# Edge attributes converted in 17 chunks inside the loop, instead of in three thirds ahead of it

### What is the reference?

```python
h = jax.nn.silu(edge_attr @ W1 + b1)              # (edges, 8) -> (edges, 64)
We = (h @ W2 + b2).reshape(-1, IN_C, OUT_C)       # a 16 x 16 matrix per edge
msg = jnp.einsum('ei,eio->eo', x[src], We)
summed = jax.ops.segment_sum(msg, dst, num_segments=N_NODES)
...                                               # mean, root, layernorm, silu
...                                               # two GIN convolutions, log_softmax, layernorm
```

### What was edited?

The attributes are laid out in 17 chunks, each the edges of three units, 384 columns of 128 partitions. The first chunk is loaded early and split by VectorE alone before the table is built; the others are loaded, split (one cast and subtraction in each of the first two quarters of every third unit, the last cast in the third) and stored during the loop. ScalarE no longer takes part in the split. The constant fills of `stack`, `hid` and `table_rest` stand before VectorE's first wait. The buffers `ea_now` and `ea_part` live in the loop's memory; `guard`, `gin_cols` and `gin_mid` now share memory with it, so the load of `guard` waits for the loop's last value. The load of source rows into the two `src_l` buffers is as before, but the second comes behind the first stack. The diff, cut:

```diff
-EA_CHUNKS = 3
-EA_N = EDGE_N * EDGE_F // P
+EA_UNITS = 3
+EA_CHUNKS = UNITS // EA_UNITS
+EA_E = EDGE_N // EA_CHUNKS
+EA_N = EA_E * EDGE_F // P
 K1 = HIDDEN + 1
 TILE_SLOTS = 8
...
-        ea_part = [split_sb(f"ea_part{k}", [P, EA_N], bf16) for k in range(SPLITS)]
-        ea_left = [[split_sb(f"ea_left{k}{b}", [P, EA_N // EA_CHUNKS], f32) for b in range(2)] for k in range(2)]
-        split.close()
 
         general, general_sb = scope()
...
+        ea_part = [conv_sb(f"ea_part{k}", [P, EA_N], bf16) for k in range(SPLITS)]
         src_hot = [conv_sb(f"src_hot{s}", [P, WHOLE + 1, ONEHOT * P], bf16) for s in range(2)]
         src_h = conv_sb("src_h", [P, UNITS, ONEHOT], f16)
...
             sp.dma_start(src_rows_sb[:, :], src_rows).then_inc(rows_in, 16)
+
+            def load_attributes(c):
+                sp.dma_start(ea_now[:, :], edge_attr_flat[:, EA_N * c:EA_N * c + EA_N]).then_inc(ea_in, 16)
+
+            load_attributes(0)
             sp.wait_ge(x_row_zeroed, 1)
             for dram, row in row_blocks(x_rows, x_row[:, :, :, :].rearrange("p c h f -> p c (h f)")):
                 sp.dma_start(row, dram).then_inc(x_row_in, 16)
...
                 sp.dma_start(dst, src).then_inc(consts_in, 16)
-            n = EA_N // EA_CHUNKS
-            for k in range(EA_CHUNKS):
-                sp.dma_start(ea_flat[:, n * k:n * k + n], edge_attr_flat[:, n * k:n * k + n]).then_inc(ea_in[k], 16)
             late = [(w2_now[:, :, :], w2_flat), (fold_sb[:, :], fold), (vecs_sb[:, :], vecs)]
             for dst, src in late:
...
                 def load_l(u):
-                    s = u % 2
                     if u >= 2:
                         sp.wait_ge(src_hots, u - 1)
-                    sp.dma_start(src_l[s][:, :], l_rows[u:u + 1, BY_DMA * P:].to_broadcast([P, ONEHOT * P])).then_inc(l_in[s], 16)
+                    sp.dma_start(src_l[u % 2][:, :], l_rows[u:u + 1, BY_DMA * P:].to_broadcast([P, ONEHOT * P])).then_inc(l_in[u % 2], 16)
 
                 def load_stack(g):
-                    s = g % 2
+                    s, c = g % 2, STACKED * g // EA_E
+                    at = STACKED * g - EA_E * c
                     if g >= 2:
                         sp.wait_ge(hid_made, 2 * (g - 1))
-                    chunks = {(STACKED * g) % EA_N // n, (STACKED * g + STACKED - 1) % EA_N // n}
-                    for k in sorted(chunks):
-                        sp.wait_ge(ea_stored[k], 16 * SPLITS)
+                    sp.wait_ge(ea_stored, 16 * SPLITS * (c + 1))
                     for r in range(SPLITS):
-                        at = ONES + SPLITS * EDGE_F * r
-                        sp.dma_start(stack[s][at:at + SPLITS * EDGE_F, :],
-                                     ea_parts.rearrange("s k n -> (s k) n")[:, STACKED * g:STACKED * g + STACKED]).then_inc(stack_in[s], 16)
-
-                def store_parts(k):
+                        row = ONES + SPLITS * EDGE_F * r
+                        sp.dma_start(stack[s][row:row + SPLITS * EDGE_F, :],
+                                     ea_parts[c:c + 1, :, :, :].rearrange("c s k n -> (c s k) n")[:, at:at + STACKED]).then_inc(stack_in[s], 16)
+
+                def store_parts(c):
                     for m in range(SPLITS):
-                        sp.wait_ge(ea_split[m], k + 1)
-                        sp.dma_start(ea_parts[m:m + 1, :, :].rearrange("o k (j n) -> (o k j) n", n=EA_N)[:, n * k:n * k + n],
-                                     ea_part[m][:, n * k:n * k + n]).then_inc(ea_stored[k], 16)
-
+                        sp.wait_ge(ea_split[m], c + 1)
+                        sp.dma_start(ea_parts[c:c + 1, m:m + 1, :, :].rearrange("c s k (j n) -> (c s k j) n", n=EA_N),
+                                     ea_part[m][:, :]).then_inc(ea_stored, 16)
+                    if c + 1 < EA_CHUNKS:
+                        load_attributes(c + 1)
+
+                store_parts(0)
                 sp.wait_ge(table_made, 1)
                 for k in range(SPLITS):
                     sp.dma_start(table_rest[REST * k:REST * k + REST, :], table_parts[0:REST, WHOLE, k, :]).then_inc(table_rest_in, 16)
                 sp.wait_ge(l_rows_in, 16)
                 load_l(0)
-                load_l(1)
-                store_parts(0)
                 sp.wait_ge(ones_made, 1)
                 load_stack(0)
+                load_l(1)
                 load_stack(1)
-                for k in range(1, EA_CHUNKS):
-                    store_parts(k)
                 for g in range(2, GROUPS):
                     if g % 2 == 0 and g // 2 + 1 < UNITS:
                         load_l(g // 2 + 1)
+                    if g % (2 * EA_UNITS) == 4 and g // (2 * EA_UNITS) + 1 < EA_CHUNKS:
+                        store_parts(g // (2 * EA_UNITS) + 1)
                     load_stack(g)
                 sp.wait_ge(gathered, 2 * UNITS)
...
                 sp.wait_ge(guard_moved, 16)
+                sp.wait_ge(conv_kept, UNITS)
                 sp.dma_start(guard[:, :], guard_row.rearrange("c n -> (c n)").rearrange("(p n) -> p n", p=GUARDS)).then_inc(guard_moved, 16)
                 sp.wait_ge(x1_made, 1)
...
 
-            def split_attributes(k):
-
-                n = EA_N // EA_CHUNKS
-                at = slice(n * k, n * k + n)
-                act.wait_ge(ea_in[k], 16)
-                for m in range(SPLITS):
-                    if m:
-                        act.wait_ge(ea_rest[m - 1], k + 1)
-                    act.activation(ea_part[m][:, at], ea_left[m - 1][k % 2][:, :] if m else ea_flat[:, at], ACT.Copy).then_inc(ea_split[m], 1)
-
             def silu_now(Q):
                 act.wait_ge(hid_made, Q + 1)
                 if Q >= 3:
@@ -1060,12 +1050,8 @@
                 act.activation(conv_sum[:, u, :], conv_ps, ACT.Copy).then_inc(conv_kept, 1)
 
             def merged():
-                for k in range(EA_CHUNKS):
-                    split_attributes(k)
                 act.wait_ge(ones_made, 1)
                 silu_now(0)
-                for k in range(EA_CHUNKS):
-                    act.wait_ge(ea_stored[k], 16 * SPLITS)
                 act.wait_ge(l_rows_in, 16)
                 act.wait_ge(prepared, 1)
                 signs(0)
...
             dve.memset(one_row[:, :], 1.0)
+            dve.memset(table_rest[:, :], 0.0)
+            for s in range(2):
+                dve.memset(stack[s][0:ONES, :], 1.0)
+            for b in range(3):
+                dve.memset(hid[b][:, :, HIDDEN:], 1.0)
             dve.wait_ge(first_in, 16 * FIRST)
             dve.tensor_tensor(tile_slot[:, :], dst_all_sb[:, :], tile_bases_sb[:, :], ALU.subtract)
             dve.tensor_tensor(side_slot[:, :], dst_all_sb[:, :], side_bases_sb[:, :], ALU.subtract)
@@ -1217,7 +1208,6 @@
                     ins.then_inc(table_steps, 1)
                     dve.wait_ge(table_steps, at["n"])
 
-                dve.memset(table_rest[:, :], 0.0)
                 dve.wait_ge(x_row_in, 16 * 2)
                 step(dve.tensor_copy(parts[0], whole))
...
 
-            def leave_attributes(k):
-
-                n = EA_N // EA_CHUNKS
-                at = slice(n * k, n * k + n)
-                if k >= 2:
-                    dve.wait_ge(ea_split[2], k - 1)
-                dve.wait_ge(ea_split[0], k + 1)
-                dve.tensor_tensor(ea_left[0][k % 2][:, :], ea_flat[:, at], ea_part[0][:, at], ALU.subtract).then_inc(ea_rest[0], 1)
-                dve.wait_ge(ea_split[1], k + 1)
-                dve.wait_ge(ea_rest[0], k + 1)
-                dve.tensor_tensor(ea_left[1][k % 2][:, :], ea_left[0][k % 2][:, :], ea_part[1][:, at], ALU.subtract).then_inc(ea_rest[1], 1)
+            def split_attributes(c, steps):
+
+                for m in steps:
+                    if m == 0:
+                        dve.wait_ge(ea_in, 16 * (c + 1))
+                        if c:
+                            dve.wait_ge(ea_stored, 16 * SPLITS * c)
+                    else:
+                        dve.wait_ge(ea_rest[m - 1], c + 1)
+                    dve.tensor_copy(ea_part[m][:, :], ea_now[:, :]).then_inc(ea_split[m], 1)
+                    if m < SPLITS - 1:
+                        dve.wait_ge(ea_split[m], c + 1)
+                        dve.tensor_tensor(ea_now[:, :], ea_now[:, :], ea_part[m][:, :], ALU.subtract).then_inc(ea_rest[m], 1)
 
             def source_hots(u, chunks):
                 s = u % 2
@@ -1434,19 +1426,13 @@
                 dve.tensor_copy(src_h[:, :, :], src_low[:, :].rearrange("p (u t) -> p u t", t=UNIT)[:, :, BY_DMA:]).then_inc(prepared, 1)
 
             def merged():
+                split_attributes(0, range(SPLITS))
                 build_table()
                 dve.wait_ge(consts_in, 16 * CONSTANTS)
-                for s in range(2):
-                    dve.memset(stack[s][0:ONES, :], 1.0)
-                for b in range(3):
-                    dve.memset(hid[b][:, :, HIDDEN:], 1.0)
```

(31 more changed lines are left out.)

### Where does the old version spend its time?

How to read it: one execution, slowest core, us unless ns; L and a number is a source line. 1 busy time by engine, 2 the same in 40 slices (tenths; PEclk the granted TensorE clock), 3 DMA queues, 4 the chain that set the end, 5 groups by cost and what they waited for, 6 DMA issues and landing times.

```text
span 778.2 us, 32326 instructions
## 1 busy us (share of the span) xinstructions
PE 652.8 (84%) x13129; PEld 579.7 (74%) x13129; DVE 558.0 (72%) x1801; ACT 563.0 (72%) x1565; POOL 418.6 (54%) x412
## 2 busy tenths in 40 slices
PE   0028999999999999999999999999999989198891
PEld 0028888888888888888888888888888875097781
DVE  4856878778777877777787778777777857873233
ACT  0447999999999999999999999999999970101002
POOL 0885677767767766776677767677776300000000
PEclk9977999999999999999999999999999985589795
DMA  9542222222222222222132222222222130100000
GB/s 283 167 152 77 50 62 61 64 47 63 60 61 51 67 59 51 60 59 65 45 66 58 60 51 66 59 52 59 59 67 45 49 78 9 13 4 3 3 4 12
DMA packets 46368, 47.11 MB, mean 61 GB/s; under 512 B 22194, under 2 KB 29617, under 8 KB 45831
## 3 DMA queue, kind: packets, MB, share of 16 engines
q1 hardware_dynamic: 33159, 41.60, 18.4%
q0 software_dynamic: 13056, 3.37, 5.3%
HBM read 39.17 MB, written 5.74 MB: 58 GB/s over the span
## 4 chain that ended last, share of the span: by engine, by line
PE 40%; ACT 40%; DVE 10%; issue 8%; DMA 1%; SPq 1%; ACTq 0%; DVEq 0%
PE bank L724 14%; ACT dense_src L1051 14%; ACT adjacency L1030 9%; ACT z_sb L1042 8%; PE bank L780 7%; PE bank L901 7%; ACT hid_now L1020 5%; PE bank L771 5%; PE bank L740 2%; ACT groups_sb L1056 2%; PE bank L726 2%; DVE conv_to_node L1377 1%; ACT ea_part L1014 1%; DVE ea_left L1253 1%; DMA columns_sb<-in_columns 1%
## 5 line engine op out<-in xcount | busy, mean ns | idle before, releaser
L627 POOL DMA_INDIRECT x_src<-in_x_rows,src_all_sb x408 | 418.4, 1025 | 191.8 <-issue 129.2
L1051 ACT ACTIVATE dense_src<-iota_all,sign_bias 128x128 bf16<-128x128 f16 x816 | 263.3, 417 | 1.5 <-issue 1.5
L724 PE MATMUL bank<-table_parts,src_hot 128*128 128x128 bf16 x3672 | 244.7, 222 | 14.7 <-DVE picked L1283 14.2
L724 PEld LDWEIGHTS bank<-table_parts,src_hot 128*128 128x128 bf16 x3672 | 222.6, 99 | 21.8 <-issue 15.0
L1030 ACT ACTIVATE adjacency<-bank 128x600 fp8e4<-128x600 f32 x204 | 145.9, 715 | 48.0 <-PE bank L780 45.9
L1283 DVE TENSOR_TENSOR picked<-bank,mask 128x512 f32<-128x512 f32 x102 | 70.6, 692 | 121.4 <-issue 78.9
L771 PE MATMUL bank<-x_slot,hid_now 64*65 64x64 f32 x3264 | 142.7, 226 | 16.1 <-ACT z_sb L1042 11.3
L1297 DVE TENSOR_SCALAR dense_key<-iota_all,tile_key 128x150 bf16<-128x150 f16 x816 | 155.4, 262 | 0.0
L771 PEld LDWEIGHTS bank<-x_slot,hid_now 64*65 64x65 f32 x3264 | 117.4, 137 | 31.1 <-issue 25.3
L1042 ACT ACTIVATE z_sb<-bank 65x512 f32<-65x512 f32 x204 | 124.3, 609 | 0.9 <-PE bank L771 0.9
L1265 DVE TENSOR_SCALAR src_hot<-src_l,columns_sb 128x1024 bf16<-128x1024 f16 x204 | 92.7, 497 | 0.0
(11 more groups left out here) (169 smaller groups left out, 447.3 us busy)
## 6 DMA issues: line engine op xcount, KB each, us to landing
stack<-ea_parts SPq DMA_DIRECT2D x306, 48.0 KB
src_l<-l_rows SPq DMA_DIRECT2D x51, 256.0 KB
x_src<-in_x_rows,src_all_sb POOLq DMA_INDIRECT x408
ea_parts<-ea_part SPq DMA_DIRECT2D x9, 544.0 KB, 2.8
ea_flat<-in_edge_attr_flat SPq DMA_DIRECT2D x3, 1088.0 KB, 12.5
dst_all_sb<-in_dst_all SPq DMA_DIRECT2D x1, 408.0 KB, 3.2
tile_bases_sb<-in_tile_bases SPq DMA_DIRECT2D x1, 408.0 KB, 4.7
src_low<-in_side_bases SPq DMA_DIRECT2D x2, 204.0 KB, 5.1
```

The source lines that it names most:

```text
L627: pool.indirect_dma_start(out=x_src[b][:, t, :], out_offset=None, in_=table_x, in_offset=bass.IndirectOffsetOnAxis(ap=src_all_sb[:, UNIT * ...
L724: pe.matmul(gathered_ps(t), src_hot[u % 2][:, c, at:at + P], table_parts[:, c, k, :], start=(c == 0 and k == 0), stop=False, skip_group_ch ...
L1051: ins = act.activation(dense_src[Q % AHEAD][:, t, :], iota_l[:, 0:P], ACT.Sign, bias=sign_bias[:, tile:tile + 1])
```

### What were the times without the change?

| | |
|---|---|
| time, median of 3 runs | 776.06 us (775.34 to 776.15) |
| the profiled execution: time, span | 779.97 us, 778.2 us |
| busy over the span: PE, DVE, ACT, POOL | 84%, 72%, 72%, 54% |
| 24.3 to 63.5 us: PE, DVE, ACT busy | 8.54, 26.83, 18.45 us of 39.20 |
| 300 to 500 us (loop): PE, DVE, ACT, POOL busy | 191.50, 156.31, 183.50, 141.22 us of 200 |
| 640 to 700 us (after the loop): PE, DVE busy | 40.29, 46.05 us of 60 |
| VectorE's first wait, for the first loads | 8.29 us, to 9.99 us |

### What was predicted before the run?

TensorE and ScalarE were taken to bound the loop, VectorE the start: 26.7 us removed, 2.2 added, a 4.6 us gather exposed, net about 20 us earlier, with a leak up to 5 us; likeliest 758 us, range 754 to 766.

### Faster or slower?

New time over old: 0.9735, so faster.

| | before | after |
|---|---|---|
| time, median | 776.11 us (4 runs, 775.34 to 778.75) | 756.66 us (4 runs, 754.48 to 758.79) |
| ratio after to before | | 0.9735, 95% interval 0.9709 to 0.9762 |
| the profiled execution: time, span | 779.97 us, 778.2 us | 756.13 us, 754.3 us |
| busy: PE, DVE, ACT, POOL | 84%, 72%, 72%, 54% | 86%, 76%, 72%, 54% |
| end of VectorE's first wait | 9.99 us | 8.90 us |

The time fell by 19.5 us, by the interval 18.5 to 22.6 us. In these traces the loop is as long as before and begins 23.2 us earlier, of which 1.1 us are the first wait's. A second trace of the kernel before has a loop of 583.65 us, so equal means within some 2 us. The traced execution of the kernel before lay 3.9 us above its median, which is why the traces differ by more than the medians.

The account below looks back on a forecast made before the run.

Parts of the forecast that it names:

- VectorE's serial start: Ahead of the loop: VectorE was taken as the bound, running fills and attribute splits in series; there the change acts.
- these 18.1 us: Before the first pick: the attributes' other two thirds were said to hold VectorE from 39.46 to 57.54 us.
- the forecast's sum: At the start: 1.8 + 6.8 + 18.1 = 26.7 us removed for fills, first third and other thirds; 2.2 added.
- the gather that comes to light: Before the loop: the first half's gather, hidden under the later thirds, was to show, at 4.6 us pick to pick.
- The chunk's price: One 384-column chunk split before the loop: about 0.43 us a subtraction, about 2.2 us for the five operations.
- The leak into the loop: In the loop: 16 chunks of 2.2 us mostly vanish; 0 to 0.3 us leaks per chunk, up to 5 us.
- VectorE's idle time before the picks: In one loop unit: 0.81 and 1.55 us, 2.4 together, expected to take up most of a chunk's split.
- The later load of `guard`: The guard load, made later by the change, was said still to precede its reader; no size was given.
- The strongest way to the other side: In the loop: splits delay placed rows, TensorE waits out each, 16 x 2.2 = 35 us, giving 791; slower had 0.06.

### Why was the prediction right?

The main cause is the earlier start of an unchanged loop. The loop's first keys come at 40.31 us instead of 63.48, and the loop takes 585.48 us instead of 585.52 (583.65 in a second trace of the kernel before). The time fell from 776.1 to 756.7 us, 19.5 us; 758 us was forecast, with 754 to 766 as the range.

**VectorE's serial start was the bound: right, but ScalarE's casts were part of it.** In the kernel before, with the second and last third of the attributes not converted and their loads and stores still done, the time was 764.0 us, 12.9 us less. That alone is two thirds of the gain. By the traces, from the end of VectorE's first wait to the loop's first keys, the 22.1 us are made up so: 18.08 us between the end of the first unit's source one-hots (`src_hot`) and the first pick (`picked`, VectorE's read of the first gather) became 4.12 us, 13.96 less; the first third (6.83 us) became one chunk (2.26 us), 4.57 less; the fills moved into the wait, 1.97 us (with them put back alone this stretch took 33.38 us instead of 31.41, and the kernel 759.6 us); from the first to the second pick it took 3.27 us instead of 4.61, 1.34 less. That is 21.8; the rest lies in small gaps.

The forecast called these 18.1 us VectorE's. The chain that ended last in the kernel before (start us, us, engine, tile, line) shows two engines in turns:

```profile
39.54 2.35 DVE ea_left L1253
41.91 2.02 ACT ea_part L1014
43.96 2.44 DVE ea_left L1256
46.42 3.93 ACT ea_part L1014 x2
50.44 2.44 DVE ea_left L1253
52.90 2.02 ACT ea_part L1014
54.98 2.31 issue
...
58.38 1.12 PE bank L724 x9
```

ScalarE's casts take 7.97 us of it, in which VectorE waits; its own subtractions are some 10 of the 18.1 us. The change removes both, so the forecast's sum holds.

**A term mis-sized: the gather that comes to light.** The first gather, no longer hidden by the conversions, was put at the time between the two picks before, 4.6 us. It measured 4.1 us (31.59 to 35.71). The gathers themselves are alike: from the first matmul to the pick behind it, it took 3.77 us before (58.38 to 62.15) and 3.78 after (31.93 to 35.71). What was counted too much is the first pick, which the time from pick to pick holds: 0.84 us until the next matmul, where the gather after began 0.34 us into its stretch. The same choice missed that the second gather would get shorter. Before, it came behind 14.3 us with nearly no matmul, in which the granted clock averaged 0.62, and ran at first at 0.50, the lower level of 1.2 GHz; after, it follows the first gather by a microsecond and its tiles of nine matmuls take 0.67 us at a granted clock of 1.00. Two rows of the windows view before, and one after (columns: window and length in us, busy time and count of PE, PEld, DVE, ACT and POOL, granted clock, DMA share, GB/s):

```profile
44.10:58.40 14.30, 0.14 (x3) 0.05 (x2) 8.09 (x6) 6.93 (x4) 12.12 (x7) 0.62 0.43 160
58.40:60.70 2.30, 2.30 (x23) 2.30 (x24) 2.13 (x5) 2.28 (x2) 1.90 (x2) 0.50 0.28 81
```

```profile
36.50:39.00 2.50, 2.39 (x40) 2.25 (x40) 2.23 (x6) 0.00 (x0) 2.00 (x2) 1.00 0.07 7
```

The Trainium skill says in "TensorE: Matmul & The Clock Gate", section "Loop structure matters more than you think", that the loop nest decides whether matmuls stay warm; these two stretches agree, 0.50 behind the idle time and 1.00 without it. It does not always happen: in the kernel before without the conversion of its later thirds the second gather followed the first as closely, and took 5.08 us from pick to pick. Together the two mis-sized terms are about 2 us of start, which the traces show and the medians are too coarse to confirm.

**The chunk's price: right by luck of two errors.** One chunk of 384 columns was priced at five operations of 0.43 us each, scaled by columns from a subtraction, 2.2 us; measured were three casts of 0.36 and two subtractions of 0.56 us, 2.26 us from the first to the next work. Scaling left out a fixed part: 2176 columns took 2.41 us and 384 took 0.56, so a subtraction costs 1.03 ns a column and some 0.16 us besides (an estimate from these two). A cast of the same 384 columns is cheaper, 0.36 us. The Trainium skill's "VectorE: DVE Perf Modes", section "Mode 2×_2P — use both read ports for one tensor", has a single-source f32 operation at twice the rate of a two-tensor one, which can't use that mode; the 0.36 and 0.56 us agree: half the price a column beside the same fixed part would be 0.16 + 0.20 = 0.36 us (an estimate).

**The leak into the loop: 0 to 5 us allowed, under 1 us seen.** The 16 later chunks, 2.2 us of VectorE each, were to cost 0 to 0.3 us apiece. With them not converted at all, the loop took 585.50 us and the kernel 754.9 us, against 585.48 and 756.7 with them. Since the loop of one kernel varies by 2 us between traces, TensorE's waits say it more sharply: it waited for placed rows (`x_slot`, which VectorE makes and TensorE multiplies) once, for 0.8 us at the loop's start, which neither the kernel before nor the one without the conversions does, and not in the later chunks. VectorE's idle time before the picks took up most of a chunk's 2.2 us, as forecast: 0.71 and 1.55 us in a unit without a conversion, none and 0.44 in one with it. The later load of `guard` cost nothing that the traces show: from the loop's end to the end of the span it took 128.5 us, before 129.2.

**The strongest way to the other side, 791 us if TensorE waits for the placed rows: close at hand.** With each cast in the loop done three times the kernel took 789.1 us, and TensorE waited 16 times more for placed rows, 23.2 us in all, while its gathers, at the lower clock behind many of these waits, were busy for 12.3 us more. In the kernel as it is the placed rows of a chunk's second quarter come 0.30 to 0.61 us before TensorE reads them. What is hidden here is hidden by half a microsecond, and the gain hangs on it.

### What carries over to other kernels?

A conversion that every engine waits for at the start can be cut into pieces that the loop's less loaded engine does in its gaps; its price then depends on where in the loop the pieces stand, not on that engine's busy share. Look for the first consumer behind each piece, and count the time between the producer's end and the read: here about 0.5 us. When a serial start is shortened, price what it hid (a gather of 4.1 us here) from its first matmul to its reader. A piece that comes too late can cost more than TensorE's wait: with the casts tripled, one chunk cost 3.07 us with a wait of 1.52.

### What did the runs show of the hardware that had not been expected?

With the casts in the loop tripled, a wait of 1.52 us in an otherwise busy loop was followed by a stretch of 3.8 us with a mean granted clock of 0.61. The chunk with it cost 3.07 us (14.32 us from pick to pick instead of 11.25), twice the wait. Not every such wait was followed by one.

A granted clock of 1.00 in the records did not always go with the higher rate. In the kernel before without the conversion of its later thirds the gathers' tiles took 1.07 us from start to start, twice the 0.56 us of the loop, though this row (windows view, 38.4 to 42.8 us) grants 1.00:

```profile
38.40:42.80 4.40, 4.39 (x40) 4.16 (x40) 0.00 (x0) 1.16 (x2) 3.31 (x4) 1.00 1.02 393
```

The DMA engines were busy for all of that stretch; in the kernel before, the first gather shows the same pace and clock from 39.8 to 44.1 us with a DMA share of 0.32, so a high DMA share is not needed for it. The cause stays open.
